# Rank-base sums alternate with the last visits of a chunk, and the bases are made behind two pick pieces

### What is the reference?

```python
h = emb; acc = emb
for _ in range(2):
    h = segment_sum(adj_val[:, None] * h[adj_col], adj_row, num_segments=N)   # N = 12501, 128 columns
    acc = acc + h
graph_item_embs = acc / 3
...   # 50 items of each session are gathered from it, pooled, and scored against all nodes
```

### What does the change do?

`rank_first` of chunk k+2 is called before quad 65 instead of before quad 68 (`groups` is 7, `QUADS[k]` is 72), and TensorE sums one group of seven bases before each of quads 65 to 71. All 49 were summed behind quad 71 before. On VectorE, in `rank_first`, the bin bases are computed behind two of the seven pick pieces instead of behind all seven; this holds for all five chunks. For chunks 0 and 1 the bases are still summed in a loop behind `rank_first`.

```diff
-KEEP = 4
 ...
+            groups = NB // BG
             for q in range(rounds * TURN, QUADS[k]):
-                if q == QUADS[k] - KEEP and k + 2 < K:
-                    rank_first(k + 2)
+                if k + 2 < K and q >= QUADS[k] - groups:
+                    if q == QUADS[k] - groups:
+                        rank_first(k + 2)
+                    rank_group(k + 2, q - QUADS[k] + groups)
                 apply_turn(k, 0, q)
             if k + 2 < K:
                 rank_rest(k + 2)
 ...   VectorE, rank_first
-                for g in range(NB // BG):
+                def pick(g):
                     at = slice(g * BG * c, (g + 1) * BG * c)
                     dve.tensor_tensor(seen[e, at], seen[e, at], oh[e, at], ALU.mult).then_inc(s_pick, 1)
+                for g in range(2):
+                    pick(g)
                 dve.wait_ge(s_cum, k + 1)
 ...   five short operations that make the bases
                 dve.sem_inc(s_base, 1)
+                for g in range(2, NB // BG):
+                    pick(g)
 ...   TensorE
+            def add_bases(k, g):
+                c, e = CHUNKS[k], slice(0, EP)
+                for u in range(BG):
+                    pe.wait_ge(s_based, k * NB + g * BG + u + 1)
+                    pe.matmul(ps_rank[0][e, 0:c], ident[e, e], picked[e, u, 0:c], start=False, stop=False,
+                              skip_group_check=True).then_inc(s_pickf, 1)
+
             def rank_rest(k):
                 c, e = CHUNKS[k], slice(0, EP)
                 dst = ps_rank[0][e, 0:c]
-                def add_bases(i):
 ...
-                loop(pe, NB // BG, add_bases)
                 pe.matmul(dst, zero_b[:, e], iota_t[:, 0:c], start=False, stop=True,
                           skip_group_check=True).then_inc(s_rank, 1)
 ...
             rank_first(0)
+            loop(pe, NB // BG, lambda g: add_bases(0, g))
             rank_rest(0)
 ...
             rank_first(1)
+            loop(pe, NB // BG, lambda g: add_bases(1, g))
             rank_rest(1)
 ...
-                merged(pe, k, apply_quad, perm_turn, close_banks, rank_first, rank_rest)
+                merged(pe, k, apply_quad, perm_turn, close_banks, rank_first, add_bases, rank_rest)
```

More of the change, by code:

```diff
@@ L383, in loop, with merged @@
                     body(i)
-        def merged(eng, k, apply_turn, perm_turn, finish, rank_first, rank_rest):
+        def merged(eng, k, apply_turn, perm_turn, finish, rank_first, rank_group, rank_rest):
             rounds = min(TG[k] // W // TURN, CHUNKS[k + 1] // PW // MIX) if k + 1 < K else TG[k] // W // TURN
@@ L758, in _ @@
                     dve.sem_inc(s_sorted, 1)
-                merged(dve, k, apply_turn, perm_turn, evacuate, rank_first, rank_rest)
+                merged(dve, k, apply_turn, perm_turn, evacuate, rank_first, lambda k, g: None, rank_rest)
             dve.wait_ge(s_acc, ADDED + mm_base[K] * W)
```

### Where does the old version spend its time?

The page is one execution under the profiler, slowest core; times in us unless marked ns, Lnnn a source line. Parts: engine busy times, 40 slices in busy tenths (PEclk is TensorE's granted clock), DMA queues, the critical chain, the costliest instruction groups (busy, mean ns, idle before and its releaser), DMA issues.

```text
span 4547.6 us, 84478 instructions
## 1 busy us (share of the span) xinstructions
PE 3202.9 (70%) x20531; PEld 2744.1 (60%) x20532; DVE 3392.0 (75%) x10502; ACT 1531.2 (34%) x4534; POOL 2882.5 (63%) x2829
## 2 busy tenths in 40 slices
PE   4959957994998599665455655656666564669798
PEld 3849956884887499655455555555556553335454
DVE  7979987998898799765766876867758656446565
ACT  3949915970894299000000000000000004435453
POOL 2465774678277647777377767677777763766640
PEclk9979988997999799987777987978878877788889
DMA  0011120111012111242332212122222213898973
GB/s 9 0 28 36 49 55 15 40 49 44 19 49 51 30 27 49 61 106 53 95 92 53 52 48 52 46 52 53 53 52 53 52 48 78 51 100 129 114 122 146
DMA packets 150465, 263.01 MB, mean 58 GB/s; under 512 B 48559, under 2 KB 101086, under 8 KB 145086
## 3 DMA queue, kind: packets, MB, share of 16 engines
q0 software_dynamic: 88000, 180.40, 23.0%
q1 hardware_dynamic: 62206, 79.56, 4.9%
HBM read 195.73 MB, written 64.05 MB: 57 GB/s over the span
## 4 chain that ended last, share of the span: by engine, by line
DVE 27%; PE 23%; issue 20%; POOL 17%; DMA 7%; DVEq 6%; ACT 0%; SPq 0%; ACTq 0%; POOLq 0%
POOL arena L519 14%; PE ps_app L1058 11%; DVE arena L726 9%; DMA scores<-arena 5%; DVE arena L694 5%; POOL arena L535 3%; PE ps_val L1021 3%; DVE arena L586 3%; DVE arena L651 2%; PE ps_rank L996 2%; PE ps_idx L1018 2%; DVEq L694 2%; PE ps_app L1100 2%; DVE arena L656 2%; DVEq L700 2%
## 5 line engine op out<-in xcount | busy, mean ns | idle before, releaser
L1058 PE MATMUL ps_app<-arena 128*128 x11520 | 1725.7, 312 | 878.0 <-DVE arena L694 272.4
L1058 PEld LDWEIGHTS ps_app<-arena 128*128 128x128 f32 x11520 | 1603.0, 222 | 994.0 <-issue 991.9
L519 POOL DMA_INDIRECT arena<-in_emb,arena x1175 | 1286.2, 1095 | 636.5 <-issue 347.9
L726 DVE TENSOR_TENSOR arena<-arena,ps_app 128x256 f32 x2880 | 1196.7, 416 | 585.1 <-PE ps_app L1058 556.4
L519 POOL DMA_INDIRECT arena<-h_rows,arena x1175 | 1120.1, 953 | 450.4 <-issue 346.4
L694 DVE TENSOR_SCALAR arena<-iota_r,arena 128x256 f32<-128x256 f32 x2880 | 1205.8, 420 | 116.1 <-issue 104.4
L1201 ACT ACTIVATE arena<-arena 125x128 bf16<-125x128 bf16 x3360 | 1072.3, 569 | 109.5 <-DVE arena L649 108.9
L1225 ACT ACTIVATE arena<-arena 128x128 f32 x70 | 20.6, 296 | 1960.2 <-ACTq L1218 1958.9
L1021 PE MATMUL ps_val<-arena 125*128 125x288 bf16 x3600 | 642.2, 287 | 0.0
L535 POOL DMA_INDIRECT arena<-combined_rows,idx x400 | 389.6, 974 | 271.4 <-issue 117.4
L1018 PE MATMUL ps_idx<-arena 125*128 125x288 bf16 x2400 | 496.7, 288 | 27.5 <-ACT arena L1201 26.4
(11 more groups left out here) (181 smaller groups left out, 2298.8 us busy)
## 6 DMA issues: line engine op xcount, KB each, us to landing
scores<-arena SPq DMA_DIRECT2D x32, 1280.0 KB, 9.4
arena<-in_emb,arena POOLq DMA_INDIRECT x1175
arena<-h_rows,arena POOLq DMA_INDIRECT x1175
scores<-arena SPq DMA_DIRECT2D x8, 1130.5 KB, 20.1
arena<-combined_rows,idx POOLq DMA_INDIRECT x400, 12.0
h_rows<-arena SPq DMA_DIRECT2D x1, 6272.0 KB, 23.6
combined_rows<-arena SPq DMA_DIRECT2D x7, 896.0 KB, 8.6
arena<-in_emb SPq DMA_DIRECT2D x6, 896.0 KB
```

The source lines that it names most:

```text
L519: pool.indirect_dma_start(out=gath[:, at:at + D], out_offset=None, in_=table[:, :], in_offset=bass.IndirectOffsetOnAxis(ap=idx_s[:, TG0[k] ...
L726: ins = dve.tensor_tensor(part, part, ps_app[n][:, u, :], ALU.add)
L1058: ins = pe.matmul(ps_app[b][:, u, r * P:r * P + P], hot[:, b, u, r * P:r * P + P], gath[:, bass.ds(offs[u], D)], start=True, stop=True)
```

### How long did it take before?

| what | value |
|---|---|
| time, median of 3 runs | 4508.85 us (4504.44 to 4516.64) |
| profiled execution: its time, its span | 4549.31 us, 4547.6 us |
| TensorE matmul busy | 3202.9 us, 70% |
| VectorE busy | 3392.0 us, 75% |
| GpSimd busy | 2882.5 us, 63% |
| ScalarE busy | 1531.2 us, 34% |
| mean granted TensorE clock | 0.866 of full speed |
| rank-base matmuls (L996): first and last start | 69.6 us, 1572.6 us |

### Faster or slower?

Run time stayed within half a per cent, down by 0.22%.

The change makes the kernel slightly faster: 4503.28 us against 4514.0 us before (medians of 20 runs each), a ratio of 0.9978 with a 95% interval of 0.9971 to 0.9984, that is 10.7 us less (7 to 13 us).

A forecast was written before the change was run, and what follows sets the result against it. VectorE sets the pace ahead of the ranking, TensorE behind it: per chunk 8.5 us off, 6.15 us added, 2 us of gaps filled, then 4.3 us tail and 1 us switches, about 3 us longer over three; 4512 us, range 4497 to 4525.

The forecast's parts named there:

- Ahead of the ranking: VectorE sets the pace at 2.83 us a quad; starting the ranking three quads earlier takes 8.5 us off each chunk.
- TensorE's stream behind the ranking: TensorE sets the pace behind the ranking; from its first quad to the read of the sums are 31.6 us before.
- three quads (6.15 us): The quads moved behind the ranking join TensorE's list there at 2.05 us each, 6.15 us more per chunk.
- switches: Fourteen changes between bases and quads on TensorE, if each costs 0.05 to 0.1 us, add about 1 us per chunk.
- the gaps that bases would fill: About 2 us of gaps between TensorE's quads behind the ranking fill with bases in each chunk.
- The first two quads: Behind the ranking TensorE takes 5.46 us for two quads in the kernel before.
- The tail behind the last quad: VectorE's last adds (2.08 us), slot table (1.94 us) and hand-over put about 4.3 us between TensorE's end and the read.
- The early bases: Bases made behind two pick pieces give chunks 0 and 1 hardly anything, as TensorE reaches them after all picks are summed.
- The other side: Free switches and seven buffered bases drained faster than 0.41 us each between quads: 5 us saved per chunk, 4494 us.

### Why the prediction had the wrong sign

The prediction said about 1 us longer in each of the three chunks with a ranking inside, 3 us longer in all; the kernel became 10.7 us faster (ratio 0.9978, 0.9971 to 0.9984). That 4503.28 us lies inside its range of 4497 to 4525 us owes to the width of the range and not to the mechanism.

**The main cause.** TensorE sums the 49 rank bases and multiplies the last seven quads without a gap, instead of waiting for VectorE's one-hot tiles at the quads and keeping VectorE idle for 16 us under the bases. A quad costs 1.78 us in that stream, where VectorE's pace had been about 2.8 us. With the alternation alone, the bases still made behind all seven pick pieces, the stretch from the last common quad (the 65th of 72, the last that both kernels apply ahead of the ranking) to the next chunk takes 92.1 to 92.5 us against 94.2 to 95.8 us before, and the kernel is 10.0 us faster. With the ranking merely moved three quads earlier it stays at 94.1 to 94.5 us. Of the 9.4 us that the two traces show, 6.3 us are this, 2.1 us in each chunk; the other 3.1 us go with the earlier bases (below).

**Ahead of the ranking: right.** Three quads at VectorE's pace were priced at 8.5 us; 8.65 us came off in the trace.

**TensorE's stream behind the ranking: the step that failed.** The prediction took TensorE's time from its first instruction behind the ranking to the end of the bases before (31.6 us), added three quads (6.15 us) and switches (1 us), and took off the gaps that bases would fill (2 us): about 36.7 us. It took 32.5 us (700.43 to 732.97 us), or seven steps of 4.63 us, each seven bases (2.85 us) and a quad (1.78 us). The 4.2 us of error, twice the net saving of a chunk, have three parts:

- Each quad was charged the length of its row, 2.05 us. In a stream the next instruction starts 1.78 us after the quad did, both in the kernel before (two quads in a row in 3.83 us) and after (708.02 to 709.80 us). The end of a matmul row reaches beyond the start of the next. Over five quads this is about 1.3 us.
- The first two quads were charged 5.46 us, from the first chunk. In the next chunk the same two took 3.83 us: the first reading held a stretch at a lower clock (granted clock 0.69 of full speed from 713.5 to 719 us, so part of it at 1.2 GHz; 1.00, all at 2.4 GHz, from 1131.4 to 1136 us). Against two steps of 1.78 us this is 1.9 us.
- Switches between bases and quads were charged 1 us in all, from no row. No run shows such a cost: 2.85 and 1.78 us add up to the step of 4.63 us.

Taken from starts, in the chunk at full clock, the prediction's own terms give the right sign: 8.5 us off, three quads on at 1.78 us (5.3 us), 2.65 us of gaps filled (the four quads before took 9.77 us, 1131.44 to 1141.21 us, against four steps of 7.12 us), and a tail of 4.3 us where 0.3 us had stood. That is an estimate of about 1.8 us saved; 2.1 us were measured.

The Trainium skill, on the page "TensorE: Matmul & The Clock Gate", section "Step-by-step: what each phase is for", says that the drain of one matmul overlaps the fill of the next, so that a stream is spaced closer than a single matmul is long. This trace agrees for a row of 16: it is 2.05 us long, and the next instruction starts 1.78 us after it did. The page "Perfetto Trace Analysis" of the Trainium skill, section "Tensor Engine Instruction (MATMUL, LD_WEIGHTS)", adds that the end of a matmul in the profile is an estimate, not an observation. So starts are what to subtract.

**The tail behind the last quad: right.** The prediction put 4.3 us between TensorE's end and VectorE's read of the sums, for the last quad's adds and the slot table; 4.0 us were measured. With the slot table written among the visits instead, the three chunks take 5.5 us less than after, so about 1.8 us of each tail are that table.

**The early bases: priced too low.** They were to bring hardly anything, as TensorE reaches the bases only when all picks are summed. But with the bases made late, TensorE's wait behind the picks is sometimes 1.9 us, and the work behind such a wait began at a lower clock; with early bases it is 0.5 us, and no such stretch follows (the last section has the rows). In the ranking of chunk 1 that is 1.5 us: with early bases its 49 sums take 20.19 us, with late ones 21.87 us. In the first of the three chunks it is about 1.6 us more. With the early bases alone the two come to 3.3 us in the trace. The alternation did as well in the three chunks without early bases (276.66 us against 276.46 us in sum), where those waits were 0.84 to 1.43 us.

**The other side, as the prediction put it: half right.** It named free switches, which came true, and bases that drain faster than 0.41 us each, which did not: seven still take 2.85 us from the group's start to the quad's (705.17 to 708.02 us). Its 5 us for each chunk were too much; about 2.1 us came in two chunks and 3.6 us in the one that before had the lower clock.

### What carries over to other kernels?

When work is moved into another engine's stream, price it there by the distance from start to start of back-to-back instructions, and take that from a stretch where the engine waits for nothing; a row's length, or a stretch at a lower clock, is too dear. Two stretches that wait on different engines are worth interleaving: what is saved is the waiting in each, less whatever the new order leaves exposed behind the last piece. Short work that only needs an early result then belongs among the pieces, as the slot table did here for another 5.5 us in three chunks.

### What did the runs show of the hardware?

TensorE's clock differed with the wait between the pick sums and the row of bins (`bin_at`, six short instructions ahead of the bases). In the kernel before, all bases made late, the ranking of chunk 0 and that of chunk 1 show both cases:

```profile
69.02 0.66 PE L985 MATMUL ps_rank<-ident,bin_at 128*1 128x128 f32 x6 [0.97 <-DVE bin_at L616]
69.61 20.19 PE L996 MATMUL ps_rank<-arena,ident 125*125 125x240 f32 x98
...
306.42 0.66 PE L985 MATMUL ps_rank<-ident,bin_at 128*1 128x128 f32 x6 [1.87 <-DVE bin_at L616]
307.01 21.87 PE L996 MATMUL ps_rank<-arena,ident 125*125 125x240 f32 x98
```

Behind the wait of 1.87 us the first bases were 0.80 us apart on ScalarE, which they held up, about twice the 0.41 us that one of 49 takes at full clock. The granted clock is 0.66 from 307 to 312 us, so part of it at the lower of the two levels (1.2 GHz), and 1.00 from 312 to 328 us, all at 2.4 GHz.

The kernel before and the one with the alternation and late bases have ten such rankings between them. Four waited 1.87 to 1.91 us, and the bases or quads behind all four began at the lower clock; six waited 0.48 to 1.43 us, and those behind them ran at full clock. In the four kernels that make the bases behind two pick pieces all twenty rankings waited 0.48 to 0.51 us, and none shows the lower clock; the 49 sums of chunk 1 took 20.19 us in each. The granted clock in the stretch 305 to 320 us agrees. The lines give length, busy time and instructions of PE, PEld, DVE, ACT and POOL, the granted clock, the DMA share and GB/s; before, then after:

```profile
305.00:320.00 15.00, 13.58 (x62) 12.08 (x63) 4.41 (x15) 13.62 (x33) 11.34 (x13) 0.89 0.21 53
```

```profile
305.00:320.00 15.00, 14.49 (x81) 12.69 (x80) 5.38 (x17) 10.93 (x27) 11.35 (x13) 1.00 0.17 49
```

That the wait caused the lower clock was not tested by itself.
